# Another order of TensorE's side work and of the bond chunks in a fused attention and MLP kernel

## The edit

`bonds_of` tells which bond chunks ScalarE and TensorE handle in a slot. Before it was chunk k; now the four slots of a group have none, the first, the second, and the third with the fourth. The slots of most side work of TensorE move, many of them to the last slot of a group or behind it; a slot's side work stands behind its damage product, and MLP work also ahead of its bond products. The slots of the other engines' side work move with them. No function is added, and no work is added or removed.

```diff
--- before.py
+++ after.py
@@ -44,7 +44,7 @@
 
 def bonds_of(k):
 
-    return (k,)
+    return ((), (k - 1,), (k - 1,), (k - 1, k))[k % 4]
 
 
 ACT_ORDER = [c for k in range(NCH) for c in [(DMG, k)] + [(BOND, j) for j in bonds_of(k)]]
@@ -60,21 +60,21 @@
 V1, V2, V3, V4 = NSLOT, 2 * NSLOT, 3 * NSLOT, 4 * NSLOT
 PE_MLP = {
     "yT": V2 + 13, "gate0": V2 + 15, "up0": V2 + 15, "gate1": V2 + 17, "up1": V2 + 17, "gate2": V2 + 19,
-    "up2": V2 + 19, "gate3": V2 + 21, "up3": V2 + 21, "h1_0": V2 + 23, "h1_1": V2 + 25, "h1_2": V2 + 28,
-    "h1_3": V2 + 30, "h2_0": V3 + 1, "h2_1": V3 + 3, "h2_2": V3 + 5, "h2_3": V3 + 7, "mlpout": V3 + 9,
+    "up2": V2 + 19, "gate3": V2 + 21, "up3": V2 + 21, "h1_0": V2 + 23, "h1_1": V2 + 24, "h1_2": V2 + 27,
+    "h1_3": V2 + 28, "h2_0": V2 + 31, "h2_1": V3 + 0, "h2_2": V3 + 3, "h2_3": V3 + 4, "mlpout": V3 + 7,
 }
 PE_MLP_SECOND = {
-    "h1_0": V2 + 24, "h1_1": V2 + 26, "h1_2": V2 + 29, "h1_3": V2 + 31, "h2_0": V3 + 2, "h2_1": V3 + 4,
-    "h2_2": V3 + 6, "h2_3": V3 + 7, "mlpout": V3 + 10,
+    "h1_0": V2 + 23, "h1_1": V2 + 25, "h1_2": V2 + 27, "h1_3": V2 + 29, "h2_0": V2 + 31, "h2_1": V3 + 1,
+    "h2_2": V3 + 3, "h2_3": V3 + 5, "mlpout": V3 + 7,
 }
 PE_ATT = {
-    "cproj": V2 + 6, "maxT": V1 + 5, "maxTT": V1 + 7, "maxB": V1 + 9, "val0": V1 + 13, "ev0a": V1 + 15,
-    "ev0b": V1 + 16, "ev1a": V1 + 17, "ev1b": V1 + 18, "ev2a": V1 + 19, "ev2b": V1 + 20, "ev3a": V1 + 21,
-    "ev3b": V1 + 23, "val1": V1 + 28, "heads0": V1 + 25, "heads1": V1 + 30,
+    "maxT": V1 + 8, "cproj": V2 + 8, "maxTT": V1 + 10, "maxB": V1 + 12, "val0": V1 + 14, "ev0a": V1 + 16,
+    "ev0b": V1 + 16, "ev1a": V1 + 18, "ev1b": V1 + 19, "ev2a": V1 + 20, "ev2b": V1 + 20, "ev3a": V1 + 23,
+    "ev3b": V1 + 24, "val1": V2 + 0, "heads0": V1 + 27, "heads1": V2 + 2,
 }
 
-PE_BLOCK = [V1 + 25, V1 + 26, V1 + 27, V1 + 28, V1 + 30, V1 + 31, V2 + 1, V2 + 2]
-PE_PROJ = [-STEP + 22, -STEP + 25, -STEP + 30, -STEP + 30]
+PE_BLOCK = [V1 + 27, V1 + 28, V1 + 29, V1 + 31, V2 + 2, V2 + 3, V2 + 4, V2 + 5]
+PE_PROJ = [-STEP + 22, -STEP + 26, -STEP + 30, -STEP + 30]
 BANK = {
     "yT": 1, "gate0": 0, "up0": 1, "gate1": 0, "up1": 1, "gate2": 0, "up2": 1, "gate3": 0, "up3": 1, "h1_0": 0,
     "h1_1": 1, "h1_2": 0, "h1_3": 1, "h2_0": 0, "h2_1": 1, "h2_2": 0, "h2_3": 1, "mlpout": 0, "cproj": 3,
@@ -82,20 +82,20 @@
     "ev2b": 3, "ev3a": 2, "ev3b": 2, "heads0": 2, "heads1": 2,
 }
 ACT_AT = {
-    "tanh": [4 * g + 3 for g in range(NG)], "proj": [-STEP + 23, -STEP + 26], "copy_max": V1 + 8,
-    "exp": V1 + 12, "values": [V1 + 14, V1 + 29], "yT": V2 + 14, "gate": [V2 + 15, V2 + 17, V2 + 19, V2 + 21],
-    "h1": [V2 + 25, V2 + 27, V2 + 30, V3 + 0], "h2": [V3 + 3, V3 + 5, V3 + 7, V3 + 8],
+    "tanh": [4 * g + 3 for g in range(NG)], "proj": [-STEP + 23, -STEP + 27], "copy_max": V1 + 11,
+    "exp": V1 + 14, "values": [V1 + 15, V2 + 0], "yT": V2 + 13, "gate": [V2 + 15, V2 + 17, V2 + 19, V2 + 21],
+    "h1": [V2 + 24, V2 + 26, V2 + 28, V2 + 30], "h2": [V3 + 0, V3 + 2, V3 + 4, V3 + 6],
 }
 DVE_AT = {
     "combine": [4 * g + 6 for g in range(NG)],
     "group_max": [V1 + 3, V1 + 3, V1 + 3, V1 + 3, V1 + 4, V1 + 4, V1 + 4, V1 + 4],
-    "lag_max": V1 + 9, "subtract": [V1 + 13, V1 + 13, V1 + 13, V1 + 13, V1 + 14, V1 + 14, V1 + 14, V1 + 14],
-    "evict_a": [V1 + 19, V1 + 21, V1 + 23, V1 + 25], "evict_b": [V1 + 20, V1 + 22, V1 + 24, V1 + 27],
-    "normalise": [V1 + 31, V2 + 6], "residual": V2 + 10, "norm1": V2 + 13,
-    "gate": [V2 + 18, V2 + 20, V2 + 22, V2 + 24], "mlp_residual": V3 + 14, "norm2": V3 + 17, "copy_a": [0, 0],
-    "copy_d": [-STEP + 27, -STEP + 30],
+    "lag_max": V1 + 12, "subtract": [V1 + 15, V1 + 15, V1 + 15, V1 + 15, V1 + 16, V1 + 16, V1 + 16, V1 + 16],
+    "evict_a": [V1 + 19, V1 + 21, V1 + 23, V1 + 26], "evict_b": [V1 + 19, V1 + 22, V1 + 23, V1 + 27],
+    "normalise": [V2 + 2, V2 + 9], "residual": V2 + 12, "norm1": V2 + 15,
+    "gate": [V2 + 18, V2 + 20, V2 + 22, V2 + 24], "mlp_residual": V3 + 10, "norm2": V3 + 13, "copy_a": [0, 0],
+    "copy_d": [-STEP + 26, -STEP + 30],
 }
-POOL_AT = {"rstd1": V2 + 11, "rstd2": V3 + 14}
+POOL_AT = {"rstd1": V2 + 13, "rstd2": V3 + 11}
 
 PE_ORDER, PE_STAGE = {}, {}
 for _place, _table in enumerate((PE_MLP, PE_ATT)):
```

## What the kernel has to compute

```python
disp = (x @ W_disp).reshape(B, T, nh, bd).transpose(0, 2, 1, 3)
val = (x @ W_val).reshape(B, T, nh, hs).transpose(0, 2, 1, 3)
strain = disp_win - disp[:, :, :, None, :]              # for each of the 64 lags
bond_act = gelu(strain @ W_strain + rel_emb @ W_pos)
bond_logits = (bond_act @ W_bond)[..., 0]
damage_act = gelu(strain @ W_dmg + b_dmg)
damage = sigmoid((damage_act @ W_dmg_out)[..., 0] + b_dmg_out[0])
logits = where(cmask, bond_logits - 10.0 * damage, -inf)
weights = softmax(logits, axis=-1)
out = einsum('bntd,bntde->bnte', weights, val_win).reshape(B, T, C) @ W_cproj
x = layernorm(x + out)
h = silu(tlin(x, w1)) * tlin(x, w2)
h = gelu(tlin(h, h1)); h = gelu(tlin(h, h2))
x = layernorm(x + tlin(h, w3))
```

## Baseline

| | us |
|---|---|
| median of three runs (lowest, highest) | 2540.05 (2539.35, 2544.01) |
| the profiled execution: its time | 2543.77 |
| its span | 2542.1 |
| TensorE busy, products | 2156.9 (85%) |
| ScalarE busy | 2059.5 (81%) |
| GpSimd busy | 2046.1 (80%) |
| VectorE busy | 1819.7 (72%) |

### One profiled run, no edit

The page is one execution under the profiler, slowest core; times in us unless marked ns, Lnnn a source line. Parts: engine busy times, 40 slices in busy tenths (PEclk is TensorE's granted clock), DMA queues, the critical chain, the costliest instruction groups (busy, mean ns, idle before and its releaser), DMA issues. The chain is left out here.

```text
span 2542.1 us, 47106 instructions
## 1 busy us (share of the span) xinstructions
PE 2156.9 (85%) x20428; PEld 833.8 (33%) x20428; DVE 1819.7 (72%) x2285; ACT 2059.5 (81%) x1492; POOL 2046.1 (80%) x600
## 2 busy tenths in 40 slices
PE   5547779899897989989898898989889898998887
PEld 1002323333332333333333333323333332333453
DVE  6696776877867687786768778676876867687332
ACT  6968988898988889898888988898898889889321
POOL 7978998797988879798887978888798888979100
PEclk8978989999999999999899998999999899999999
DMA  4000404122140412204041220404122040412250
GB/s 150 1 7 15 102 8 92 26 63 59 29 87 11 92 26 63 60 23 92 12 88 30 63 59 21 93 12 87 31 62 60 22 93 13 84 30 56 62 109 9
DMA packets 426190, 133.66 MB, mean 53 GB/s; under 512 B 400000, under 2 KB 417536, under 8 KB 425472
## 3 DMA queue, kind: packets, MB, share of 16 engines
q1 hardware_dynamic: 425984, 130.65, 23.4%
HBM read 83.96 MB, written 42.47 MB: 50 GB/s over the span
## 5 line engine op out<-in xcount | busy, mean ns | idle before, releaser
L469 POOL TENSOR_TENSOR zp<-dsub,pair 128x2048 f32<-128x2048 f32 (+1 forms) x384 | 1518.9, 3980 | 125.6 <-PE LD L899 113.5
L547 DVE SCALAR_TENSOR_TENSOR zv<-pair,relR,PA 128x992 f32<-128x992 f32 (+7 forms) x1008 | 1174.7, 1215 | 215.9 <-PE LB L899 213.4
L758 ACT ACTIVATE zp<-zp 128x1856 f32<-128x1856 f32 (+8 forms) x512 | 914.1, 1785 | 28.9 <-DVE w3t L692 15.7
L758 ACT ACTIVATE zv<-zv 128x1856 f32<-128x1856 f32 (+8 forms) x512 | 913.0, 1783 | 1.4 <-DVE zv L547 1.4
L899 PE MATMUL LD<-zp,ctr 128*32 128x496 f32 (+7 forms) x4032 | 543.1, 603 | 219.0 <-ACT zp L758 218.8
L899 PE MATMUL LB<-zv,ctr 128*32 128x496 f32 (+7 forms) x4032 | 546.6, 605 | 58.1 <-ACT zv L758 50.4
L469 POOL TENSOR_TENSOR zp<-pair,dsub 128x2048 f32<-128x2048 f32 x128 | 488.6, 3817 | 68.2 <-PE LD L899 68.2
L999 PE MATMUL W<-hid,h1t 128*128 128x512 f32 x512 | 252.9, 619 | 0.6 <-DVE hid L663 0.6
L763 ACT ACTIVATE th<-LD,bcol 128x512 f32<-128x512 f32 (+7 forms) x128 | 84.5, 660 | 207.0 <-PE LD L899 206.8
L999 PE MATMUL W<-hid,h2t 128*128 128x512 f32 x512 | 248.1, 616 | 0.0
L474 POOL TENSOR_TENSOR ve<-mv,epst 128x4 f32<-128x4 f32 x32 | 6.4, 199 | 293.1 <-DVE mv L635 293.1
(11 more groups left out here) (110 smaller groups left out, 1745.2 us busy)
## 6 DMA issues: line engine op xcount, KB each, us to landing
band<-band_scratch SPq DMA_DIRECT2D x128, 512.0 KB, 4.5
band_scratch<-ev SPq DMA_DIRECT2D x64, 512.0 KB, 3.8
band_scratch<-logit SPq DMA_DIRECT2D x4, 1152.0 KB, 13.0
xTp<-in_xT SPq DMA_DIRECT2D x16, 256.0 KB, 4.5
xTv<-gmax SPq DMA_DIRECT2D x256, 16.0 KB
xTv<-in_xT SPq DMA_DIRECT2D x16, 256.0 KB, 2.7
rows<-in_x SPq DMA_DIRECT2D x16, 256.0 KB, 4.0
out<-rows SPq DMA_DIRECT2D x16, 256.0 KB, 2.3
```

Source lines behind the costliest of these rows:

```text
L469: pool.tensor_tensor(o, first_in, second_in, ALU.subtract).then_inc(zp_ready, 1)
L547: ins = dve.scalar_tensor_tensor(out=z[:, i, :, 0:w], in0=pair_at(par, BOND, lag, [[T, 2], [1, w]]), scalar=relR[:, 63 - lag:64 - lag], in ...
L758: act.activation(z, z, ACT.Gelu, bias=0.0, scale=sign).then_inc(g_ready, 1)
```

## A guess before measuring

It took handing over between four nearly level, fixed-order engines as the bound. About 97 us from GpSimd's waits and a few us from the MLP's earlier end gave 2540 - 100 = 2440 us, range 2370 to 2520.

## Timing with the edit

Slower: a run takes 2.9% more time than it did.

The changed kernel takes 2614.13 us (median of four runs, 2613.26 to 2614.91) against 2540.7 us for the kernel before (median of four runs here): a ratio of 1.0287, with a 95% interval of 1.0269 to 1.0305. It is slower by 73 us.

The account below looks back on a forecast made before the run.

Parts of the forecast that it names:

- The tanh: ScalarE's wait for a group's last damage product: most of its 206.8 us should go, not all of it time.
- the added cover: Two bond gelus instead of one between last damage gelu and tanh: about 1.8 us more for each of 128 tanhs.
- New waits: Shorter handings-over elsewhere (value rows and copy in one slot, exponent two slots behind the maximum) make new waits; no size given.
- half of GpSimd's idle time: GpSimd's waits for buffers from damage products, 193.8 us at most to give back: half gained, about 97 us.
- The MLP's earlier end: At the MLP's end, which comes earlier: a gain of a few us.
- The way to slower: Two hidden-layer parts (4 us) ahead of bond products: VectorE and ScalarE stall 3 us more per group, 2580 us; slower 0.10.

## Afterwards

### Why the prediction was wrong

**The main cause.** The change took 173 us of waiting from ScalarE at the tanh and gave it 263 us of waiting elsewhere, above all at two copies that had been put into the same slot as the late product they read: the second copy of value rows (all value copies 37.2 to 124.5 us) and the copy of yT, the transposed output of the first norm (4.4 to 110.7 us). Moving the value copy one slot later brought the time from 2614.1 to 2551.1 us. Moving also the first norm one slot earlier and the yT copy one slot later brought it to 2521.3 us, 0.7% under the kernel before (ratio 0.9929, 0.9914 to 0.9943). Three entries of the tables thus hold 93 us, more than the whole loss of 73.

**The tanh: right in size, but not by the added cover.** The forecast said that clearing TensorE's queue ahead of a group's last damage product and putting a second bond gelu in front of the tanh would take away most of 206.8 us. It fell to 33.9, and stayed at 32 to 36 us in the four further kernels that kept both parts of the change. With the new order of bond chunks alone (the lag) it was 161.2 us, with the moved tables alone 52.2: the moved work did most of it, the lag the rest. The forecast had spread the 206.8 us evenly, 1.6 us for each of 128 tanhs; the kernel before has 73 such waits, of up to 6.3 us.

**New waits: the step that failed.** The forecast named shorter handings-over, the value rows with their copy in one slot and the exponent two slots behind the maximum, and gave them no price; it counted half of GpSimd's idle time as gained instead, 97 us. The value copy could have been priced roughly from the diff. An engine that runs its list in order covers a wait only with the work that stands between. Ahead of the value copy there was a single gelu of 1.05 us, and TensorE had 3.70 us of one hidden layer, two bond products, the band products, a damage product and 1.98 us more to do before the value product: the copy waited 8.24 us in one turn of the timeline, and 7.8 on average over 16 turns. The yT chain was not named at all. The broadcast of the maximum went from slot 9 to 12 while the transpose of y stayed in slot 13, and on VectorE the norm stands behind four subtractions that need the broadcast; so 3.65 us of broadcast, 2.42 of subtracting and 1.36 of norm came one after the other right ahead of the transpose. In the kernel before the broadcast stood four slots ahead of the transpose, and in a turn of its timeline the norm was done 14.9 us before the transpose (1092.62 to 1107.54).

**The wrong engine was counted.** GpSimd's idle time was taken as what could be given back. It is filled from ScalarE's side: its buffers come free when the damage product has run, and that runs after ScalarE's gelu (218.8 of TensorE's 219.0 us of idle time ahead of damage products in the kernel before). With ScalarE standing elsewhere, GpSimd's waits for damage products rose from 181.7 to 329.8 us; with the two copies and the norm mended they were 237.5 us, still more than before, in a kernel that is faster than before. The sum that follows the time is ScalarE's: with 2055 to 2060 us of work and 13 to 15 us at the ends, its waits were 468.1 us in the kernel before (span 2542.1), 543.8 in the changed one (2612.7), 478.7 with the value copy mended (2548.7), 449.6 with yT mended as well (2519.5). That is bookkeeping for one engine, and the moved entries show that it is the cause. The Trainium skill, "Perfetto Trace Analysis", section "Identifying the Most-Contended Engine", advises to start from the engine with the highest occupancy and not to judge TensorE by its busy share. Of the others ScalarE stood highest before, 81% against 80 and 72, and the time did follow its waits, though shares so close do not tell by themselves.

**The MLP's earlier end: about right, and small.** A few us were expected from the last batches. From the start of the last tanh to the end it took 169.4 us before (2372.7 to 2542.1) and 167.4 after (2445.3 to 2612.7).

**The way to slower was named, with the wrong path.** The prediction held that two hidden-layer parts ahead of the bond products would make these late, and that VectorE and ScalarE would stall there. VectorE's wait for them did rise, from 213.4 to 487.0 us, but ScalarE's wait for bond differences was 0.0, and the combination of tanh and bond bank, also feared for, waited 12.5 us instead of 176.8. With the two copies and the norm mended VectorE still waited 397.3 us for bond products, and the kernel was faster than before. The path is real where the side work stays in its old slots: with the lag alone (2684.8 us) VectorE's subtractions began 6.14 us behind the broadcast instead of 0.07, after 4.85 us of waiting for a bond product, and ScalarE stood 105.1 us at the exponent. In the changed kernel the exponent comes two slots later and waits 14.9 us.

**What one wait hides.** With yT alone mended (norm and copy moved, the value copy left), 98 us left it and 57 came up at the exponent two gelus further on, in part perhaps because the moved norm now delays the subtractions, so the time fell by 34 us. With both mends and the exponent moved one slot too, 71 us left the exponent, 29 came up at the gates, and the time fell by 35 us, to 2486.0 us (ratio 0.9787, 0.9772 to 0.9801). So the idea behind the change can be worth 55 us in this kernel once four entries stand elsewhere. 146.1 us at the hidden layers' copies, 100.8 at the gates and 45.5 at the value copy are left there. How far they can go was not tried.

**The clock is not the root.** The mean granted clock of TensorE fell from 0.948 to 0.921 in the changed kernel. But with the two copies and the norm mended it was 0.936, still under that of before, and the kernel was faster than before. The lower clock goes with the standing; its share of the 73 us was not measured by itself.

### What to carry to other kernels

Where engines run fixed lists, taking a wait from one place moves the engine to its next wait sooner: price each consumer of the side work that moves, by the work of its own that stands between the producer's issue and its turn, and not only the wait that the change is about. A copy put into the same slot as its product is covered only by what its own engine has to do in that slot, however much other work was put ahead of that product. A move that is right can lose by one slot, so look at each new row in the list of waits of the busiest engine, and move that entry alone, before the idea is given up.

### What the runs showed of the hardware

TensorE's clock follows what it did before. The stages around the yT wait in the changed kernel (stretch, its length, busy times, granted clock):

```profile
core 0: us, PE busy (x) PEld busy (x) DVE busy (x) ACT busy (x) POOL busy (x), PEclk, DMA share, GB/s
1116.00:1120.00 4.00, 4.00 (x44) 1.39 (x36) 4.00 (x5) 2.46 (x2) 4.00 (x2) 1.00 0.15 43
1120.00:1124.00 4.00, 0.95 (x10) 0.51 (x4) 3.44 (x8) 0.00 (x0) 4.00 (x2) 0.84 0.00 0
1124.00:1128.00 4.00, 3.38 (x19) 0.61 (x17) 1.54 (x2) 3.36 (x3) 4.00 (x2) 0.50 0.00 0
...
1144.00:1148.00 4.00, 4.00 (x40) 2.41 (x36) 3.57 (x5) 3.85 (x3) 1.94 (x1) 1.00 0.02 4
```

While it waited for the norm it was busy 0.95 us in 4; in the next stretch the granted clock was 0.50, the lower level of 1.2 GHz, and from 1144 it was back at 1.00, or 2.4 GHz. A damage product in between, at 1137.86, took 1.86 us instead of 1.0. The kernel before has such a stretch in the same part of a turn: TensorE was busy 0.81 us in the 6 from 1098, had a granted clock of 0.50 from 1104 to 1108, and was at 1.00 again from 1112. The Trainium skill, "TensorE: Matmul & The Clock Gate", section "What's actually happening", says that recent activity sets this clock and that it has these two levels; the 0.50 and 1.00 here agree, and the 0.84 is the mean of a stretch that holds a change.
